# Diagonal blocks of the adjacency transposed on the chip instead of loaded, the early weights loaded last, and one array in loading order

### What does this kernel compute?

```python
x = x + gnn(layernorm(x), W, adj)          # x: 8 x 2048 x 128 f32, one batch entry a core
x = x + mamba2(layernorm(x), ...)

def gnn(H, W, A):                          # A = adj: 2048 x 2048 f32
    HW = H @ W
    A_norm = relu((A + A.T) * 0.5)
    D = sum(A_norm, axis=1)
    d = where(D > 0, D ** -0.5, 0)
    L = eye(N) - d[:, None] * A_norm * d[None, :]
    return relu(L @ HW)

def mamba2(x, W_in, conv_w, conv_b, dt_bias, A_log, D, norm_w, W_out, W_lin, b_lin):
    z, xBC, dt = split(x @ W_in)           # 256, 384, 4 columns
    xBC = silu(causal_conv4(xBC, conv_w) + conv_b)
    dt = softplus(dt + dt_bias); A = -exp(A_log)
    Y = chunked state-space scan over 16 chunks of 128 tokens, 4 heads of 64, state 64
    Y = (Y + xh * D) * silu(z)
    Y = Y * rsqrt(mean(Y * Y) + eps) * norm_w
    return (Y @ W_out) @ W_lin + b_lin
```

### What was edited?

Of the transpose, the diagonal block of each row is no longer loaded: TensorE transposes the loaded block into a PSUM bank of its own, and VectorE adds it in a second, smaller addition. The mirrors so have three banks instead of four. The ring has six slots, each smaller by a block. The pieces of adjacency and transpose lie in one array, in the order of loading. The early weights (output weights) are loaded behind the late ones, and their product and its scaling stand after the load. The orders of all engines are arranged anew; each one's own work beside this is the same.

```diff
-PIECE_MAX = max(b - a for _, a, b in PIECES) * P
-PIECE_AT = [0]
-for _j, _a, _b in PIECES:
-    PIECE_AT.append(PIECE_AT[-1] + (_b - _a) * P * P)
+PIECES_T = [(_j, max(_a, _j + 1), _b) for _j, _a, _b in PIECES]
+PIECE_MAX = max(b - a for _, a, b in PIECES_T) * P
+def places():
+    at, end = [], 0
+    for (_, a, b), (_, at_a, at_b) in zip(PIECES, PIECES_T):
+        mid = end + (b - a) * P * P
+        at.append((end, mid, mid + (at_b - at_a) * P * P))
+        end = at[-1][2]
+    return at
+PIECE_AT = places()
...
-RING = 5
+RING = 6
...
-        p_mir = bank[LQ:]
+        p_mir, p_diag = bank[LQ:7], bank[7]
...
-                cols, take = slice(a * P, b * P), slice(PIECE_AT[n], PIECE_AT[n + 1])
-                sp.dma_start(S_[:, j, cols], adj[take].rearrange("(p c) -> p c", p=P)).then_inc(piece_in[n], 16)
+                cols, take = slice(a * P, b * P), slice(*PIECE_AT[n][:2])
+                landed = diag_in[j] if a == j else piece_in[n]
+                sp.dma_start(S_[:, j, cols], adj[take].rearrange("(p c) -> p c", p=P)).then_inc(landed, 16)
                 wait(sp, added, n - RING + 1)
-                sp.dma_start(at[n % RING][:, 0:(b - a) * P], adj_t[take].rearrange("(p c) -> p c", p=P)).then_inc(piece_in[n], 16)
-                if n == WC_IN_AT:
-                    sp.dma_start(w_early, early).then_inc(wc_in, 16)
+                _, a, b = PIECES_T[n]
+                take = slice(*PIECE_AT[n][1:])
+                if a < b:
+                    sp.dma_start(at[n % RING][:, 0:(b - a) * P], adj[take].rearrange("(p c) -> p c", p=P)).then_inc(piece_in[n], 16)
                 if n == SMALL_AT:
                     sp.dma_start(w_late[:, :], late).then_inc(w_landed, 16)
+                    sp.dma_start(w_early, early).then_inc(wc_in, 16)
...
             def add(n):
                 j, a, b = PIECES[n]
-                dve.wait_ge(piece_in[n], 32)
-                cols = S_[:, j, a * P:b * P]
-                v_.tensor_tensor(cols, cols, at[n % RING][:, 0:(b - a) * P], ALU.add).then_inc(added, 1)
+                _, first, b = PIECES_T[n]
+                cols = S_[:, j, first * P:b * P]
+                if a == j:
+                    if first < b:
+                        dve.wait_ge(diag_in[j], 16)
+                        dve.wait_ge(piece_in[n], 16)
+                        v_.tensor_tensor(cols, cols, at[n % RING][:, 0:(b - first) * P], ALU.add)
+                    dve.wait_ge(diag_mm, j + 1)
+                    blk = S_[:, j, j * P:(j + 1) * P]
+                    v_.tensor_tensor(blk, blk, p_diag[:, 0:P], ALU.add).then_inc(added, 1)
+                else:
+                    dve.wait_ge(piece_in[n], 32)
+                    v_.tensor_tensor(cols, cols, at[n % RING][:, 0:(b - a) * P], ALU.add).then_inc(added, 1)
...
@@ mirror(m)
-                if m == WC_SLOT:
-                    pe.wait_ge(wc_done, 1)
-                wait(pe, mir_done, m - 3)
+                wait(pe, mir_done, m - 2)
...
+            def diagonal_t(j):
+                pe.wait_ge(diag_in[j], 16)
+                wait(pe, added, pieces_to(j - 1) + 1 if j else 0)
+                t_.transpose(p_diag[:, 0:P], S_[:, j, j * P:(j + 1) * P], ident[:, :]).then_inc(diag_mm, 1)
...
@@ TensorE's out_weights()
-                wait(pe, mir_done, WC_SLOT - 3)
+                pe.wait_ge(added, len(PIECES))
                 for i in range(2):
-                    ins = t_.matmul(p_mir[WC_SLOT % 4][:, i * P:(i + 1) * P], woT[:, i * P:(i + 1) * P], wl,
+                    ins = t_.matmul(p_diag[:, i * P:(i + 1) * P], woT[:, i * P:(i + 1) * P], wl,
                                     start=True, stop=True)
...
@@ the order on TensorE around the end of the load
             product(12, 0)
             product(13, 0)
             product(14, 0)
             product(15, 0)
+            product(8, 1)
+            gnn_weights(0)
             product(14, 2)
-            gnn_weights(0)
-            product(13, 1)
+            out_weights()
...
```

More of the change, by code:

```diff
@@ L37 @@
 SS_AFTER = 2
-WC_IN_AT, SMALL_AT = 5, 25
+SMALL_AT = 25
 POOL_GATES = 3
@@ L42 @@
 PROMPT = 8
-WC_SLOT = 6
 SPRAY = 16
@@ L138, in over, with gnn_mamba @@
     return a.to_broadcast(shape)
-def gnn_mamba(nc, x, adj, adj_t, early, late, out):
+def gnn_mamba(nc, x, adj, early, late, out):
     with ExitStack() as ctx:
@@ L237, in gnn_mamba @@
         aexp_done, aneg_done = sem("aexp_done"), sem("aneg_done")
+        diag_in, diag_mm = [sem(f"diag_in{j}") for j in range(KT)], sem("diag_mm")
         wc_mm, wc_done = sem("wc_mm"), sem("wc_done")
@@ L462, in _ @@
             scaled_c(0, 3)
+            gate(0, 1)
             gate(0, 0)
-            gate(0, 1)
             decayed_x(1, 0)
+            decayed_x(1, 1)
             scaled_c(1, 0)
@@ L480, in _ @@
             add_squares(1)
+            scaled_c(2, 1)
             decayed_x(2, 1)
-            scaled_c(2, 1)
-            rms_pow(1)
             decayed_x(2, 2)
             scaled_c(2, 2)
+            rms_pow(1)
+            scaled_c(2, 3)
             decayed_x(2, 3)
-            scaled_c(2, 3)
             gate(2, 0)
@@ L494, in _ @@
             scaled_c(3, 1)
+            decayed_x(3, 2)
             bias(2)
-            decayed_x(3, 2)
             scaled_c(3, 2)
             rms_pow(2)
+            scaled_c(3, 3)
+            decayed_x(3, 3)
             bias(3)
-            decayed_x(3, 3)
-            scaled_c(3, 3)
             rms_pow(3)
@@ L618, in _ @@
             relu(3)
+            mirrored(0)
             relu(4)
-            mirrored(0)
             relu(5)
@@ L624, in _ @@
             relu(7)
+            relu(8)
+            relu(9)
             mirrored(2)
-            table(ACT.Exp, 3)
-            relu(8)
             mirrored(3)
-            relu(9)
-            relu(10)
             mirrored(4)
             mirrored(5)
+            relu(10)
             mirrored(6)
+            relu(11)
             mirrored(7)
-            relu(11)
+            relu(12)
             mirrored(8)
             mirrored(9)
-            relu(12)
             relu(13)
@@ L653, in _ @@
             relu(18)
+            table(ACT.Exp, 3)
             mirrored(19)
@@ L698, in _ @@
             exp_dt(1)
+            graph_product(2)
             tap3(1, 0)
-            graph_product(2)
+            exp_e(0, 1)
             exp_l(0, 1)
             tap3(1, 2)
-            exp_e(0, 1)
             cum_t(1)
@@ L707, in _ @@
             tap3(1, 1)
-            table(ACT.Exp, 7)
             exp_l(0, 3)
+            table(ACT.Silu, 0)
+            silu_z(1, 1)
             table(ACT.Silu, 2)
-            silu_z(1, 1)
             norm2(2)
@@ L718, in _ @@
             exp_e(0, 3)
+            silu_x(1, 2)
             silu_x(1, 1)
-            silu_x(1, 2)
             tap3(2, 0)
+            graph_product(3)
             exp_l(1, 1)
-            graph_product(3)
             cum_t(2)
+            exp_e(1, 0)
+            tap3(2, 1)
+            square(0, 1)
             square(0, 0)
-            exp_e(1, 0)
             exp_e(1, 1)
-            square(0, 1)
             exp_l(1, 2)
-            tap3(2, 1)
             tap3(2, 2)
             exp_l(1, 3)
+            table(ACT.Exp, 1)
             exp_e(1, 2)
@@ L736, in _ @@
             silu_x(2, 0)
+            silu_z(2, 0)
             normed_t(3)
             silu_z(2, 1)
-            silu_z(2, 0)
+            silu_x(2, 1)
             silu_x(2, 2)
-            silu_x(2, 1)
-            table(ACT.Exp, 5)
+            table(ACT.Exp, 7)
             exp_dt(3)
             exp_l(2, 0)
-            table(ACT.Exp, 1)
             exp_e(2, 0)
@@ L748, in _ @@
             tap3(3, 0)
+            square(1, 1)
+            exp_e(2, 1)
             square(1, 0)
-            square(1, 1)
             exp_l(2, 2)
-            exp_e(2, 1)
             tap3(3, 2)
@@ L757, in _ @@
             exp_e(2, 2)
+            exp_e(2, 3)
             exp_l(3, 0)
-            exp_e(2, 3)
             silu_x(3, 0)
-            silu_z(3, 0)
-            table(ACT.Silu, 4)
             silu_z(3, 1)
             table(ACT.Silu, 6)
+            silu_z(3, 0)
             silu_x(3, 2)
+            table(ACT.Silu, 4)
             silu_x(3, 1)
             exp_e(3, 0)
+            square(2, 0)
+            square(2, 1)
             exp_l(3, 1)
-            square(2, 1)
-            square(2, 0)
+            table(ACT.Exp, 5)
+            exp_e(3, 1)
             exp_l(3, 2)
-            exp_e(3, 1)
             exp_e(3, 2)
             exp_l(3, 3)
+            exp_e(3, 3)
             square(3, 0)
-            exp_e(3, 3)
             square(3, 1)
@@ L919, in link @@
                     wait(dve, cum_mm, f)
+                    if f == 0:
+                        dve.wait_ge(aneg_done, 1)
                     ins = v_.tensor_tensor(dA[:, 0:size].rearrange("p (c h) -> p c h", h=H), dt,
@@ L1024, in _ @@
             add(3)
+            stats(0)
             degree(0)
             normed_x(0)
+            add(4)
```

(320 more changed lines are left out.)

48 lines of the change are left out of this document (20 added, 28 removed).

### What does the profiler show before the change?

How to read it: one execution, slowest core, us unless ns; L and a number is a source line. 1 busy time by engine, 2 the same in 40 slices (tenths; PEclk the granted TensorE clock), 3 DMA queues, 4 the chain that set the end, 5 groups by cost and what they waited for, 6 DMA issues and landing times.

```text
span 185.2 us, 3403 instructions; the slowest of 8 cores (183.3 to 185.2 us)
## 1 busy us (share of the span) xinstructions
PE 159.1 (86%) x1000; PEld 99.5 (54%) x1000; DVE 131.8 (71%) x431; ACT 119.8 (65%) x312; POOL 80.7 (44%) x116
## 2 busy tenths in 40 slices
PE   0006289998999999999999999898999999999993
PEld 0002035563655565444454576565677867587883
DVE  1534376737858687241985499999999999979772
ACT  2140625396885697114679979999799789885520
POOL 7902113203542467232005054416695368559932
PEclk9999958999999999999999999999999999999997
DMA  5999999999999820000003000040002110031011
GB/s 94 263 299 340 329 320 332 340 317 300 334 292 323 272 75 4 2 0 0 0 0 85 4 0 2 0 90 0 0 4 49 39 57 2 5 87 57 4 57 57
DMA packets 11473, 22.38 MB, mean 121 GB/s; under 512 B 1216, under 2 KB 4416, under 8 KB 11456
## 3 DMA queue, kind: packets, MB, share of 16 engines
q1 hardware_dynamic: 11456, 22.17, 39.8%
HBM read 19.55 MB, written 1.05 MB: 111 GB/s over the span
## 4 chain that ended last, share of the span: by engine, by line
PE 46%; DVE 16%; DMA 13%; ACT 12%; issue 6%; SPq 3%; POOL 2%; DVEq 0%; POOLq 0%; ACTq 0%
PE bank L1336 14%; DMA work<-in_adj_t 13%; PE bank L1406 7%; ACT graph L523 4%; ACT graph L516 4%; PE bank L1463 3%; PE bank L1473 3%; PE bank L1327 3%; DVE graph L950 2%; DVE graph L801 2%; PE bank L1372 2%; PE bank L1359 2%; PE bank L1503 2%; PE bank L1427 2%; DVE x L1015 1%
## 5 line engine op out<-in xcount | busy, mean ns | idle before, releaser
L1336 PE MATMUL bank<-graph,xd 128*128 128x512 f32 x128 | 65.1, 631 | 19.2 <-DVE graph L823 19.1
L1336 PEld LDWEIGHTS bank<-graph,xd 128*128 128x128 f32 x128 | 23.2, 201 | 39.5 <-issue 32.3
L516 ACT ACTIVATE graph<-graph 128x512 f32<-128x512 f32 (+7 forms) x26 | 19.9, 766 | 26.5 <-DVE graph L801 26.4
L364 POOL TENSOR_TENSOR rsd<-deg,half 128x1 f32<-128x1 f32 x16 | 11.8, 740 | 44.6 <-DVE deg L814 44.5
L801 DVE TENSOR_TENSOR graph<-graph,work 128x512 f32<-128x512 f32 (+7 forms) x26 | 22.7, 885 | 10.9 <-DMA work<-in_adj_t 10.9
L950 DVE SCALAR_TENSOR_TENSOR graph<-graph,w_late 128x512 f32<-128x512 f32 x36 | 27.2, 780 | 0.1
L523 ACT ACTIVATE graph<-bank 128x512 f32<-128x512 f32 (+3 forms) x36 | 18.7, 527 | 4.8 <-PE bank L1327 4.8
L1406 PE MATMUL bank<-xnT,w_late 128*128 128x512 f32 x40 | 21.2, 617 | 0.5 <-ACT work L586 0.5
L1327 PEld LDWEIGHTS bank<-ident,graph 128*128 128x128 f32 x120 | 14.4, 143 | 13.5 <-ACT graph L516 6.8
L604 ACT ACTIVATE graph<-bank,ncum 128x128 f32<-128x128 f32 x64 | 18.4, 379 | 2.5 <-PE bank L1429 2.4
L1327 PE MATMUL bank<-ident,graph 128*128 128x128 f32 x120 | 16.9, 279 | 1.3 <-ACT graph L516 1.3
(11 more groups left out here) (114 smaller groups left out, 317.3 us busy)
## 6 DMA issues: line engine op xcount, KB each, us to landing
graph<-in_adj SPq DMA_DIRECT2D x5, 448.0 KB, 11.5
work<-in_adj_t SPq DMA_DIRECT2D x5, 448.0 KB, 14.6
graph<-in_adj SPq DMA_DIRECT2D x5, 384.0 KB, 12.4
work<-in_adj_t SPq DMA_DIRECT2D x5, 384.0 KB, 11.9
graph<-in_adj SPq DMA_DIRECT2D x5, 320.0 KB, 9.8
work<-in_adj_t SPq DMA_DIRECT2D x5, 320.0 KB, 9.5
graph<-in_adj SPq DMA_DIRECT2D x6, 256.0 KB, 6.2
work<-in_adj_t SPq DMA_DIRECT2D x6, 256.0 KB, 6.2
```

Of the source, the lines that this page charges most:

```text
L364: g_.tensor_tensor(rsd[:, j:j + 1], deg[:, 2, j:j + 1], half[:, 0:1], ALU.pow).then_inc(rsd_done, 1)
L516: a_.activation(cols, cols, ACT.Relu, accum_out=rsp[:, j, slot:slot + 1]).then_inc(relu_done, 1)
L1336: ins = t_.matmul(p_lap[q][:, :], xd[:, k, :], S_[:, k, q * LT:(q + 1) * LT], start=(k == 0), stop=(k == KT - 1))
```

### How long did it take before?

| | |
|---|---|
| time, median of 3 runs | 187.18 us (186.24 to 187.57) |
| the profiled execution's own time | 186.88 us |
| its span, slowest core (all: 183.3 to 185.2) | 185.2 us |
| TensorE busy, VectorE busy | 159.1 us (86%), 131.8 us (71%) |
| ScalarE busy, GpSimd busy | 119.8 us (65%), 80.7 us (44%) |
| bytes moved by DMA | 22.38 MB |
| mean granted TensorE clock, cores | 0.975 to 0.991 |

### What did the forecast say?

DMA and TensorE were taken to bound the load, VectorE the time from 97 us. Bytes, added transposes and work put off net 1.4 to 1.8 us at the first graph output; 1.6 us remain, giving 185.6 us, range 183.6 to 187.9.

### Faster or slower?

New time over old: 1.0038, so close to no change.

The changed kernel takes 187.56 us (median of 20 runs), the kernel before, run beside it, 186.88 us (median of 20). The ratio is 1.0038, with a 95% interval of 1.002 to 1.0056: 0.4% slower. One run of each kernel is left out of the ratio: 194.9 us of the changed kernel, where the four cores of one die had a lower clock, and 207.0 us of the kernel before.

The account below looks back on a forecast made before the run.

Parts of the forecast that it names:

- TensorE limits the load from 32 us on: Load stage: TensorE starved at first but full from 32 us, so earlier bytes help only if TensorE gets work earlier.
- the 3.8 us by which the last piece lands earlier: Load stage: 16 blocks fewer save 3.2 us at 325 GB/s; with early weights behind, the last piece lands about 3.8 us earlier.
- full from 97 us on: After the load: VectorE was taken to be full from about 97 us.
- its work is the same, so it keeps what it gets: Behind the load: VectorE, full with unchanged work, keeps the earlier start; 1.6 us remain of the 3.8.
- The lead of the load: End of the load stage: the first graph output leaves about 1.4 to 1.8 us earlier, perhaps more.
- the 1.4 us up to the fourth row: Load stage: about four rows landed by 32.36 us, so 4 x 0.20 us plus 0.6 us of early weights come off.
- 0.2 us a row: Transpose loads: one 64 KB block less per row saves 0.20 us at 325 GB/s, 3.2 us in all.
- one product less: TensorE before the first graph weights: one product fewer stands there, 0.86 us.
- the multiplications of the output weights: TensorE before the first graph weights: these no longer stand there; no size given.
- 1.4 less 1.3: Load stage: 1.4 us off the path, against 16 added TensorE transposes of 1.8 us, some 1.3 us in the full stretch.
- the 1.6 us of the forecast: Whole kernel: the part of the 3.8 us said to remain, as VectorE keeps what it gets.
- The way to the other side that was named: Load stage: VectorE waits for diagonal transposes, three mirror banks delay degrees; 0.2 us on 12 rows, 2.4 us, about 188 us.

### Why the forecast of 185.6 us was wrong

The forecast: TensorE limits the load from 32 us on, so of the 3.8 us by which the last piece lands earlier some 1.4 to 1.8 us reach the first graph output; VectorE, full from 97 us on, has the same work there and keeps that gain. The time came out at 187.56 us, inside the range of 183.6 to 187.9 us, but 0.4% slower where it was to be 0.8% faster than the 187.18 us known then.

**The step that failed** is "its work is the same, so it keeps what it gets". The list of instructions behind the load is nearly the same, but the change also arranges the orders of all engines anew, and with that their durations change. In the stretch from the last graph output to the first operands of the last group VectorE has 96 instructions in both kernels and needs 34.2 us before and 36.3 to 37.0 us after. (VectorE is also full later than forecast: the busy tenths show 5 and 4 between 97 and 106 us, and 9 only from 106.5 us on. Nothing of the outcome hangs on it.) **The main cause of the measured outcome**: VectorE operations are held by GpSimd operations that the new orders put beside them. Two weigh most, of 128x16 elements: the last step of `dt` (the step sizes of the state-space part) and the product `dA` of the last group start while GpSimd adds squares (128x512, 1.28 us) and scales (0.72 us). They take 1.24 and 0.65 us instead of 0.17 each, and TensorE stands 1.21 us before the cumulative sums that need them. With one wait added, so that GpSimd starts its addition only after `dA`, both take 0.17 us again and the kernel takes 185.77 us, 1.8 us less. With all orders of before behind the changed load it takes 185.37 us, 0.8% faster than the kernel before. With the new orders behind the old load it takes 190.16 us. So the load's part of the change is a gain and the new orders are the loss; together they make 0.4% slower. Of the 2.2 us between the orders (by the ratios) the wait gives back 1.8. What it leaves in the stretch, 34.9 us instead of 34.2, goes with a third small operation held for 0.65 us and with longer convolution taps; these were read from the trace, and no run removes them.

The Trainium skill, "SBUF — State Buffer", section "SBUF: two separate sides", says that VectorE and GpSimd share a pair of SBUF ports as "an **exclusive lock**, not a bandwidth split", and that a VectorE operation with two SBUF inputs needs it against a GpSimd operation that reads SBUF. The traces agree: both held operations read two SBUF tiles, and both end 0.03 to 0.04 us after the GpSimd operation, on every core. VectorE operations with one input in PSUM, such as the state update (0.24 to 0.28 us) and the scaled result (0.33 to 0.34 us), took no longer beside GpSimd than alone.

**The lead of the load** was under-sized at the first graph output: 2.7 us instead of 1.4 to 1.8. The last piece landed 4.0 us earlier, where 3.8 were forecast. Of these only the 1.4 us up to the fourth row were counted, because TensorE is full from there on, and that mechanism held: with 0.85 MB loaded again the fourth row is done 1.5 us later, the last row 1.2 us later and the first graph output 1.2 us later, although the last piece lands 3.2 us later (64.5 instead of 61.3 us, medians of the eight cores). Only the size of the bytes was wrong. It was put at 0.2 us a row, so 0.6 us for the three rows of the first four that this kernel loads in full; it is twice that. The other 1.5 us of the lead come from what was left alone there: one more block in the second row, the new order of the load stage, the early weights last, six slots, and TensorE work put off behind the first output. No run parts them.

The work put off was in the forecast too, as one product less (0.86 us) and the multiplications of the output weights, for which no number was given; without these the terms add up to 0.1 us (1.4 less 1.3). It is no gain by itself: with the old orders behind the changed load, the second graph output comes 17.1 us after the first instead of 16.2, and of the 2.6 us of lead there 1.7 us reach the end. That this is so near the 1.6 us of the forecast is luck: the lead at the first output was larger than it said, and part of the work put off had to be paid back, of which it said nothing.

TensorE's clock explains little of the lead. Between 17 and 32 us 0.77 to 0.89 was granted before, and 1.00 on all cores after. But in the kernel with the old load and the new orders behind it two of the eight cores also had 1.00 in that window, and their first graph outputs, at 76.5 and 76.9 us, are hardly ahead of those of the other six, at 76.6 to 77.4 us.

**The way to the other side that was named**, VectorE waiting for the transposes of diagonal blocks and three mirror banks instead of four, isn't what happened. VectorE idles for those transposes 1.8 us in four waits (core 4), and the stage still ended 2.7 us earlier. What three mirror banks cost by themselves no run shows.

**On the slowest core the stretch has 0.6 us more**, and they go with TensorE at half clock. After the change, cores 1, 4 and 6 have a granted clock of 0.83 between 150 and 160 us, the other five 1.00; before, all eight have 1.00. These three need 36.9 to 37.0 us for the stretch, the others 36.3, and one of them, core 4, is the slowest core. With the blocks of 0.85 MB loaded again one core has 0.83 there, and it too needs 37.0 us where the other seven need 36.3. Neither the kernel with one wait more nor the one with the old late orders shows it on any core in that window. Nor does the kernel with the new late orders behind the old load, in which TensorE stands idle ahead of the cumulative sums just as long (1.2 us); so the idle time alone isn't the cause, and what is stays open.

### What carries over to other kernels?

VectorE and GpSimd orders are one schedule. Before a small VectorE operation on the chain with two SBUF inputs, look at what GpSimd runs at that moment (a cast with one input was held too, see below); if it starts a long operation that nobody waits for, let it wait for the small one. Compare the duration of one instruction before and after, not only busy shares: a held instruction counts as busy.

A gain made in one stage is to be measured at the first milestone behind it and again at each later one. If it shrinks in one stretch with the same instructions, the cause lies there, and a kernel with the old order from that point on shows it in one run.

### What did the runs show of the hardware?

A tiny VectorE operation isn't slowed in proportion by a GpSimd operation but held to its end: 0.17 us became 1.24 us beside an addition of 1.28 us, and 0.65 us beside a scaling of 0.72 us. It isn't special to the changed kernel: before, a 128x16 cast with one SBUF input took 1.24 us on every core and ended 0.03 to 0.04 us after a GpSimd gate. Larger ones are hit too. Convolution taps of 128x512 take 0.72 to 0.75 us; 61 of them in the traces of before and after took 1.10 to 1.72 us beside GpSimd, and each of these ended 0.54 to 0.55 us after the GpSimd operation. The longest on core 0 took 1.72 us beside two gates (2.95 us for both), where two taps took 1.76 us elsewhere:

```profile
113.58 1.76 DVE L976 SCALAR_TENSOR_TENSOR graph<-graph,w_late 128x512 f32<-128x512 f32 x2
...
123.19 1.72 DVE L976 SCALAR_TENSOR_TENSOR graph<-graph,w_late 128x512 f32<-128x512 f32 x1
```

TensorE's granted clock fell to half for single cores in the middle of one and the same program, while others went on at full clock. Two cores of the changed kernel in the stretch from 150 to 160 us, the first at full clock (core 3), the second not (core 4):

```profile
150.00:160.00 10.00, 8.66 (x78) 5.92 (x78) 9.93 (x28) 7.67 (x18) 5.72 (x8) 1.00 0.01 2
```

```profile
150.00:160.00 10.00, 8.79 (x76) 6.42 (x76) 9.35 (x25) 6.50 (x18) 5.54 (x7) 0.83 0.01 2
```

The levels are 1.2 and 2.4 GHz; the core at the lower one did two TensorE instructions fewer in those 10 us and three VectorE instructions fewer.
